# A graph layer with cosine attention: half of the symmetric cosines, each exponential used in both directions

**Trace summary.** One profiled execution on the slowest core, in us unless ns is written; L12 is line 12 of the kernel. 1 busy time (PEld: TensorE's weight loads), 2 busy tenths in 40 slices (PEclk: granted clock), 3 DMA queues, 4 the chain that ended last, 5 costly groups with the idle time before them and its releaser, 6 DMA issues.

```text
span 1844.6 us, 44781 instructions
## 1 busy us (share of the span) xinstructions
PE 1826.4 (99%) x19602; PEld 1452.8 (79%) x19602; DVE 1240.1 (67%) x1495; ACT 1273.3 (69%) x1218; POOL 1223.8 (66%) x690
## 2 busy tenths in 40 slices
PE   7999999999999999999999999999999999999999
PEld 5777777777777777777777777777778888888888
DVE  8899998888997787778777877877775111011111
ACT  7989998888888889888988998898885000000000
POOL 7998999898988888888888888888871000000000
PEclk9999999999999999999999999999999999999999
DMA  9987877799978777677777777777438554545520
GB/s 148 162 141 103 102 111 120 95 113 121 108 107 101 107 103 102 95 92 104 93 101 100 106 103 100 110 96 113 112 109 292 200 176 176 180 166 197 192 103 12
DMA packets 196760, 229.38 MB, mean 124 GB/s; under 512 B 22484, under 2 KB 169940, under 8 KB 192468
## 3 DMA queue, kind: packets, MB, share of 16 engines
q0 software_dynamic: 141440, 67.12, 46.4%
q1 hardware_dynamic: 29700, 146.29, 21.7%
q10 hardware_dynamic: 25424, 13.11, 2.6%
HBM read 352.32 MB, written 75.50 MB: 232 GB/s over the span
## 4 chain that ended last, share of the span: by engine, by line
PE 96%; ACT 2%; DVE 1%; issue 1%; DMA 0%; ACTq 0%; DVEq 0%
PE cos_ps L1051 35%; PE cos_ps L1138 13%; PE top_ps L1097 12%; PE top_ps L1105 12%; PE top_ps L1099 12%; PE top_ps L1138 12%; ACT xe L570 1%; ACT ustage L566 1%; PE cos_ps L1112 0%; PE cos_ps L1027 0%; ACT asb L499 0%; DVE xe L913 0%; DVE ptmp L665 0%; DMA asb<-x_in 0%; ACT asb L480 0%
## 5 line engine op out<-in xcount | busy, mean ns | idle before, releaser
L423 POOL TENSOR_TENSOR ustage<-xe,ustage 128x1024 f16<-128x1024 f32 x512 | 1095.1, 2141 | 162.6 <-ACT xe L570 154.7
L913 DVE TENSOR_TENSOR xe<-cos_ps,arena 128x1024 f32<-128x1024 f32 x512 | 626.4, 1224 | 218.3 <-PE cos_ps L1051 132.9
L566 ACT ACTIVATE ustage<-xe,ebias,ab 128x1024 f16<-128x1024 f32 x512 | 635.1, 1240 | 125.0 <-DVE xe L913 123.9
L570 ACT ACTIVATE xe<-xe,ebias,ab 128x1024 f32<-128x1024 f32 x512 | 628.7, 1228 | 0.5 <-POOL ustage L423 0.4
L1097 PE MATMUL top_ps<-h,ustage 128*128 128x129 f16 x4096 | 516.0, 220 | 1.0 <-ACT asb L555 0.5
L1099 PE MATMUL top_ps<-hlo,ustage 128*128 128x128 f16 x4096 | 515.3, 219 | 0.0
L1099 PEld LDWEIGHTS top_ps<-hlo,ustage 128*128 128x128 f16 x4096 | 400.8, 98 | 58.6
L1097 PEld LDWEIGHTS top_ps<-h,ustage 128*128 128x128 f16 x4096 | 400.7, 98 | 56.5 <-ACT asb L555 3.7
L1105 PE MATMUL top_ps<-h,ustage 128*128 128x129 f16 x4096 | 315.8, 220 | 2.3 <-POOL ustage L423 2.3
L846 DVE TENSOR_REDUCE top_ps<-arena 128x8 f32<-128x1024 uint16 x256 | 311.6, 1217 | 0.0
L1051 PE MATMUL cos_ps<-uT_hi 128*128 128x512 f16 x1024 | 304.7, 379 | 2.7 <-DVE uT_lo L810 1.4
(11 more groups left out here) (139 smaller groups left out, 1058.1 us busy)
## 6 DMA issues: line engine op xcount, KB each, us to landing
at_scratch<-arena SPq DMA_DIRECT2D x128, 512.0 KB, 6.0
arena<-adj_in_dram POOLq DMA_DIRECT2D x120, 512.0 KB, 11.2
arena<-at_scratch SPq DMA_DIRECT2D x26, 2048.0 KB, 8.8
xe<-at_scratch SPq DMA_DIRECT2D x6, 2048.0 KB, 8.9
arena<-adj_in_dram POOLq DMA_DIRECT2D x16, 256.0 KB, 23.4
h_scratch<-asb SPq DMA_DIRECT2D x16, 256.0 KB, 7.6
arena<-h_scratch SPq DMA_DIRECT2D x16, 256.0 KB, 6.3
ustage<-h_scratch ACTq DMA_DIRECT2D x8, 512.0 KB, 4.1
```

The lines of the kernel that those rows point to most:

```text
L423: nc.gpsimd.tensor_tensor(elo[:, n % ES, :], ef[:, n % XS, :], ehi[:, n % ES, :], ALU.subtract).then_inc(elo_done, 1)
L566: nc.scalar.activation(ehi[:, n % ES, :], xm[:, n % XS, :], ACT.Exp, bias=ebias[:, 0:1], scale=ab[:, 1:2]).then_inc(ehi_done, 1)
L570: nc.scalar.activation(ef[:, n % XS, :], xm[:, n % XS, :], ACT.Exp, bias=ebias[:, 0:1], scale=ab[:, 1:2]).then_inc(ef_done, 1)
L913: nc.vector.tensor_tensor(xm[:, n % XS, :], cos_ps[:, slot_of(n), :], at8[:, m % W, :, n % B], ALU.mult).then_inc(x_done, 1)
```

**Timings so far.**

| what | before |
| --- | --- |
| time, median of 3 | 1846.31 us |
| span of the profiled execution | 1844.6 us |
| TensorE matmul (PE) busy | 1826.4 us, 99% |
| TensorE weight load (PEld) busy | 1452.8 us, 79% |
| ScalarE (ACT) busy | 1273.3 us, 69% |
| VectorE (DVE) busy | 1240.1 us, 67% |
| GpSimd (POOL) busy | 1223.8 us, 66% |
| chain that ended last | PE 96%, ACT 2%, DVE 1%, issue 1% |

**Task.**

```python
h = jnp.maximum(_layernorm(x, axis=-1), 0.0)
# with x = h inside the layer:
deg = jnp.clip(adj.sum(axis=1), 1.0)
dis = deg ** (-0.5)
adj_norm = dis[:, None] * adj * dis[None, :]
diffusion = adj_norm @ x - x
norms = jnp.maximum(jnp.linalg.norm(x, axis=-1), COS_EPS)
sim = x @ x.T / (norms[:, None] * norms[None, :])
attn = jax.nn.softmax(beta * sim * adj, axis=1)
layer = diffusion + jax.nn.sigmoid(alpha) * (attn @ x - x)
# result
x = x + layer
```

**Modification.** For a pair of a panel and a tile that lies in an earlier panel, the cosines are made once and the exponentials are used for both directions: as they stand, and transposed. The units go from 512 to 288, in a new order; 224 of them are mirrored. Since `adj` is not symmetric, the mask can no longer stand in front of the exponential: the kernel makes exp(cosine) - exp(0) for every pair, splits it into an fp16 head and tail that lie side by side in one 32-bit word, and masks the words twice. GpSimd masks them for the own direction. For the other direction TensorE transposes the words, eight 128 x 128 blocks in 32 bits for a mirrored unit, four of them together in front of each half's cosine products, into PSUM, and VectorE masks them with the adjacency of the other direction. What masking leaves out, exp(0) times the sum over all rows of `h`, is added once at the end. VectorE now makes the tails and adds the sums of the other direction into SBUF; GpSimd takes over a first step of the row sums and much of the layer norm of later panels. The adjacency block of the other direction is partly fetched again from DRAM. The last stage has the same products.

The core of the diff; what is left out are buffers, plans of places, waits and the layer norm.

```diff
-    UNITS = PANELS * TILES
+    UNITS = []
+    BLOCKS = []
+    for g in range(CH):
+        for f in range(g):
+            first, second = (2 * g + 1, 2 * g) if (g - f) % 2 else (2 * g, 2 * g + 1)
+            BLOCKS.append((len(UNITS), g, f, first, second))
+            UNITS += [(panel, s) for panel in (first, second) for s in range(16 * f, 16 * (f + 1))]
+        BLOCKS.append((len(UNITS), g, g, 2 * g, 2 * g + 1))
+        UNITS += [(2 * g, s) for s in range(16 * g, 16 * g + 8)]
+        UNITS += [(2 * g + 1, s) for s in range(16 * g, 16 * g + 16)]
+    END = len(UNITS)
+
+    def mirrored(n):
+        return 0 <= n < END and UNITS[n][1] // PT < UNITS[n][0]
...
+    SUMS_AT = {}
+    for n in range(END):
+        plain = not mirrored(n) and not mirrored(n - 1)
+        opens = mirrored(n) and not mirrored(n - 1) and n > 0
+        SUMS_AT.setdefault(n + (2 if plain or opens else 1), []).append(n)
...
+    SLOT = []
+    for n in range(END):
+        SLOT.append(0 if n == 0 or mirrored(n) or mirrored(n - 1) or SLOT[-1] else 1)
...
+        cos_at = [banks[:, 0:2, :], banks[:, 2:4, :]]
+        turned = banks[:, 2:4, :]
+        acc_ps = banks[:, 4:7, :]
+        back_ps = banks[:, 7, :]
...
-            def rest(n):
-                pool.wait_ge(ef_done, n + 1)
-                if n >= ES:
-                    pool.wait_ge(attn_done, n - ES + 1)
-                nc.gpsimd.tensor_tensor(elo[:, n % ES, :], ef[:, n % XS, :], ehi[:, n % ES, :], ALU.subtract).then_inc(elo_done, 1)
+            def own_mask(n, half):
+                of = slice(HALF * half, HALF * (half + 1))
+                pool.wait_ge(tail_done, 2 * n + half + 1)
+                if half == 0:
+                    pool.wait_ge(at_ready, F_TURNS[F_OF[n]] + 1)
+                    if n >= 3:
+                        pool.wait_ge(own_summed, n - 2)
+                nc.gpsimd.tensor_tensor(own_words[n % 3][:, of], words[n % 2][:, of], at8[F_OF[n] % 2][:, of, UNITS[n][1] % B],
+                                        ALU.mult).then_inc(own_masked, 1)
...
+            def halve_rows(k, part):
...
+                rows = rows_words[k % RS][:, 8 * part:8 * (part + 1), :]
+
+                link(nc.gpsimd.tensor_tensor(half_sums[:, :, :], rows[:, :, 0:32], rows[:, :, 32:64], ALU.add))
+                nc.gpsimd.tensor_tensor(half_sums[:, :, 0:16], half_sums[:, :, 0:16], half_sums[:, :, 16:32], ALU.add).then_inc(half_made, 1)
...
-                nc.scalar.activation(ehi[:, n % ES, :], xm[:, n % XS, :], ACT.Exp, bias=ebias[:, 0:1],
-                                     scale=ab[:, 1:2]).then_inc(ehi_done, 1)
-                if n >= XS:
-                    act.wait_ge(elo_done, n - XS + 1)
-                nc.scalar.activation(ef[:, n % XS, :], xm[:, n % XS, :], ACT.Exp, bias=ebias[:, 0:1],
-                                     scale=ab[:, 1:2]).then_inc(ef_done, 1)
+            def exponential(n, of):
+                nc.scalar.activation(cos_at[SLOT[n]][:, of, :], cos_at[SLOT[n]][:, of, :], ACT.Exp, bias=ebias[:, 0:1],
+                                     scale=ab[:, 1:2]).then_inc(exp_done, 1)
+
+            def head(n, half):
+                if half == 0 and n >= 2:
+                    if mirrored(n - 2):
+                        act.wait_ge(turned_done, 2 * MIRROR[n - 1])
+                if n >= 2:
+                    act.wait_ge(own_masked, 2 * (n - 2) + half + 1)
+                nc.scalar.activation(halves16(words[n % 2])[:, HALF * half:HALF * (half + 1), 1], cos_at[SLOT[n]][:, half, :], ACT.Identity,
+                                     bias=cneg).then_inc(head_done, 1)
...
+                if mirrored(n):
+                    for half in range(2):
+                        act.wait_ge(cos_done, 2 * n + half + 1)
+                        exponential(n, slice(half, half + 1))
+                        exps[0] += 1
+                        act.wait_ge(exp_done, exps[0])
+                        head(n, half)
+                else:
+                    act.wait_ge(cos_done, 2 * n + 2)
+                    exponential(n, slice(0, 2))
+                    exps[0] += 1
+                    act.wait_ge(exp_done, exps[0])
+                    head(n, 0)
+                    head(n, 1)
...
-                nc.vector.tensor_tensor(xm[:, n % XS, :], cos_ps[:, slot_of(n), :], at8[:, m % W, :, n % B], ALU.mult).then_inc(x_done, 1)
+            def tail(n, half):
+                dve.wait_ge(head_done, 2 * n + half + 1)
+                w = halves16(words[n % 2])[:, HALF * half:HALF * (half + 1), :]
+                nc.vector.scalar_tensor_tensor(out=w[:, :, 0], in0=cos_at[SLOT[n]][:, half, :], scalar=cneg, in1=w[:, :, 1],
+                                               op0=ALU.add, op1=ALU.subtract).then_inc(tail_done, 1)
+
+            def back_mask(n, half):
+                m = MIRROR[n]
+                j = PAIR_OF[n]
+                s = UNITS[n][1]
+                dve.wait_ge(turned_done, 2 * m + half + 1)
...
+                nc.vector.tensor_tensor(back_words[m % 2][:, of].rearrange("p (b i) -> p b i", b=B),
+                                        turned[:, half, :].rearrange("p (b i) -> p b i", b=B), mask, ALU.mult).then_inc(back_masked, 1)
+
+            def add_back(n):
+                m, s = MIRROR[n], UNITS[n][1]
+                dve.wait_ge(back_summed, m + 1)
...
+                return nc.vector.tensor_tensor(asb[:, s, 0:P + 1], back_ps[:, 0:P + 1], asb[:, s, 0:P + 1], ALU.add)
...
+            for n in range(END + 3):
...
+                if mirrored(n - 1):
+                    back_mask(n - 1, 0)
+                    back_mask(n - 1, 1)
...
+                if n < END:
+                    tail(n, 0)
+                if mirrored(n - 2):
+                    ins = add_back(n - 2)
...
+                if n < END:
+                    tail(n, 1)
+                if n - 1 in SUMS_H:
+                    sum_halves(*SUMS_H[n - 1])
+                if n in TURN_AT:
+                    turn(TURN_AT[n])
...
+            def turn_word(n, t):
+                return nc.tensor.transpose(turned[:, t // 4, P * (t % 4):P * (t % 4 + 1)], words[n % 2][:, P * t:P * (t + 1)], ident32[:, :])
...
+                for half in range(2):
...
+                    if last_in:
+                        pe.wait_ge(tail_done, 2 * last_in[-1] + half + 1)
...
+                    if behind:
+                        pe.wait_ge(tail_done, 2 * (n - 1) + half + 1)
...
+                        if MIRROR[n - 1]:
+                            pe.wait_ge(back_masked, 2 * (MIRROR[n - 1] - 1) + half + 1)
+                        for t in range(4):
+                            last = turn_word(n - 1, 4 * half + t)
+                        last.then_inc(turned_done, 1)
+                        nc.tensor.matmul(to[:, half, :], uT_hi[:, own], uT_hi[:, at], start=True, stop=False, skip_group_check=True)
+                        nc.tensor.matmul(to[:, half, :], uT_hi[:, own], uT_lo[:, at], start=False, stop=False, skip_group_check=True)
+                        nc.tensor.matmul(to[:, half, :], uT_lo[:, own], uT_hi[:, at], start=False, stop=True, skip_group_check=True).then_inc(cos_done, 1)
...
+            def back_sums(n):
...
+                for t in range(PT):
...
+                    nc.tensor.matmul(back_ps[:, 0:P + 1], w[:, of, 1], h1[:, source, 0:P + 1], start=(t == 0), stop=False, skip_group_check=True)
+                    nc.tensor.matmul(back_ps[:, 0:P], w[:, of, 1], hlo[:, source, :], start=False, stop=False, skip_group_check=True)
+                    last = nc.tensor.matmul(back_ps[:, 0:P + 1], w[:, of, 0], h1[:, source, 0:P + 1], start=False, stop=(t == PT - 1),
+                                            skip_group_check=True)
+                last.then_inc(back_summed, 1)
+
+            for n in range(END + 2):
+                if n < END:
                     cosines(n)
+                if mirrored(n - 2):
+                    back_sums(n - 2)
+                for m in SUMS_AT.get(n, ()):
+                    own_sums(m)
```

More of the change, by code:

```diff
@@ new lines, in gnn_block_kernel @@
+    END = len(UNITS)
+    def mirrored(n):
+        return 0 <= n < END and UNITS[n][1] // PT < UNITS[n][0]
+    MIRROR = [sum(mirrored(m) for m in range(n)) for n in range(END + 1)]
+    RUNS = []
+    for n, (panel, s) in enumerate(UNITS):
+        if n == 0 or UNITS[n - 1][0] != panel:
+            RUNS.append((panel, n))
+    RUN_OF = {n: max(r for r, (_, n0) in enumerate(RUNS) if n0 <= n) for n in range(END)}
+    RUN_END = [n0 for _, n0 in RUNS[1:]] + [END]
+    COPIED = [r for r, (panel, _) in enumerate(RUNS) if panel not in [p for p, _ in RUNS[:r]]]
@@ new lines, in gnn_block_kernel @@
+    ADDED = [r for r in range(len(RUNS)) if r not in COPIED]
+    COPY_OF = {RUNS[r][0]: i for i, r in enumerate(COPIED)}
+    SUMS_AT = {}
[6 more added lines that the diff above has]
+        SLOT.append(0 if n == 0 or mirrored(n) or mirrored(n - 1) or SLOT[-1] else 1)
+    ORDER = []
```

(161 more changed lines are left out.)

1263 lines of the change are left out of this document (602 added, 661 removed), and 5 rows, old and new, of the table HSTATS.

**Outcome.** New time over old: 1.0298, so slower.

The changed kernel takes 1901.42 us (median of 4 runs, 1900.7 to 1902.45) against 1846.31 us: 1.0298 times as long, 95% interval 1.0284 to 1.0313. It is 55 us slower. The profiled execution spans 1899.7 us.

What follows compares the result with a forecast made beforehand. The prediction took TensorE to bound the units, with VectorE close behind: 1154 us for mirrored and 186 for plain units make 1340; with the head of 30 and last stage of 445, 1815 us. It predicted 1812 us, range 1765 to 1870.

Steps and rivals of the forecast that it cites:

- TensorE's work: In the units: 291 us of cosine products go, 197 us of transposes return; 1278 us, about 92 us less than before.
- the allowance for waiting: In the units, for hand-overs and bunched word transposes: 5.15 us per mirrored unit, 2.9 per plain one, 1340 us together.
- 3.7 us a unit: GpSimd's work in a mirrored unit: two masks of 1.12 us, two short integer additions and DMA issues.
- feared VectorE for its amount of work: In mirrored units VectorE comes close behind TensorE: about 4.8 us a unit against TensorE's 4.94.
- The prediction's way to the other side: Hand-over between four engines, VectorE late, sets 5.6 us per mirrored unit: 1915 us, slower; chance of slower 0.21.
- The last stage and its start: After the units: the last stage of 445 us, which TensorE fills, was said to stay.

**Why the prediction failed.**

The forecast was faster, 1812 us (its terms add up to 1815); the kernel took 1901 us. Idle time below is what TensorE's own work leaves of the distances between units, with what it loses at the lower clock.

**TensorE's work was sized rightly.** The prediction said that 291 us of cosine products go, 197 us of word transposes come, and that all units then cost TensorE 1278 us. The trace gives 1268 us for the 287 distances between the 288 units, and a mirrored unit that follows another takes 4.89 us where 4.94 were said. With the word transposes left out of 217 of the 224 mirrored units the kernel took 1796.79 us, 105 us less: their cost is real and lies on the path.

**The step that failed is the allowance for waiting.** It gave 5.15 us to each mirrored unit and 2.9 us to each plain one, 62 us in all over TensorE's own 1278. Measured were 137 us over 1268. From a mirrored unit to the next unit it was 5.19 us, of which 4.85 are TensorE's work; from a plain one 3.86 us, of which 2.89 are work (the first plain units behind mirrored ones still take some of their products). So a mirrored unit lost 0.34 us where 0.21 were allowed, and a plain one 0.98 us where 0.22 were. Of the 137 us, 88 are in the four blocks in which 8 plain, 8 mirrored and 8 plain units follow each other, and 25 in the 32 mirrored units behind the first of these; the last 64 mirrored units of the longest run of them lost 2.2 us.

**The main cause is GpSimd, to which the prediction gave 3.7 us a unit and no delay.** That figure fits under the 4.94 us of a mirrored unit; it was never set against the 2.68 us of a plain one. Beside its two masks (1.286 us each on average, 1.12 were said) GpSimd has there a load to issue (0.93 us) and a piece of the row sums (0.84 + 0.46 us), 4.62 us from unit to unit; in other places eight dependent operations on 8 numbers take 2.16 us. In 15 us around one change from plain to mirrored units (427 to 442 us) GpSimd was busy for 14.77 us and TensorE for 9.35.

**VectorE passes the delay on.** It takes its instructions in order, and a short reduction that needs GpSimd's piece stands ahead of a transpose of the adjacency and the tails. At one change it stood 2.81 us for that piece, and TensorE then 3.63 us for the tails. The prediction had feared VectorE for its amount of work, about 4.8 us a unit; in a long stretch of mirrored units it was busy for 274 of 330 us, about 4.1 us a unit, and TensorE waited for it for 1.8 us in all.

What shows it: without the halved pieces of the row sums the kernel took 1852.41 us and TensorE's idle time fell from 137 to 88 us; without most of the small operations for the later norms it took 1865.18 us, with 101 us idle; without both, 1829.45 us, with 65 us idle, below the 1846.31 us of before; with less masking in plain units besides, 1814.03 us and 51 us idle. So 137 - 51 = 86 us of the idle time go with GpSimd's work and VectorE's wait for it, more than the whole loss of 55 us. The pieces left out had also cost VectorE 0.41 us each; but with nothing left out, giving VectorE alone 52 of the 236 pieces, those near the changes, brought 1882.32 us, 19 us less, though VectorE then had more to do.

**What stays open** are the last 51 us. TensorE waits there for VectorE's tails for 25 us, most of it when mirrored units begin, behind a chain of product, exponential, head and tail, and for GpSimd's masks for 7.8 us. 15 us of the 51 are in the first 24 units. No run changed that chain.

**The prediction's way to the other side came near in time only.** It had 1915 us, by 5.6 us for every mirrored unit with VectorE late. In fact 4.89 us were kept in most, and the time was lost at the changes between the two kinds of unit, through GpSimd.

**The clock takes a part of the idle time.** Before, TensorE was granted 2.4 GHz throughout the units. After, between the first and the last cosine product, it was granted 1.2 GHz in 12 stretches, 53.3 us together, the first of which was under way when the units began. In the stretch from 438.0 to 441.4 us, which came after TensorE had stood idle for 3.63 us, its sums were 0.11 us apart instead of 0.06. At half the rate 53.3 us can cost 27 us at most. With the row sums and the norm operations left out these stretches were 25.6 us, and with less masking besides 10.2 us, so most of this part follows from the waits and is no cause of its own. The Trainium skill's page "TensorE: Matmul & The Clock Gate", Part 1, has the clock depend on how busy TensorE has been; the trace agrees in that the stretches at 1.2 GHz lie at the changes and in the first units, and none where the units take 4.89 us in a row.

**The last stage and its start took 9.1 us more** (3.8 + 4.3 + 1.0), where the forecast had no change. Its products are the same, but VectorE's casts and subtractions ahead of them ran beside additions of GpSimd, which before had nothing to do there. The groups of VectorE between 1440 and 1462 us, and of GpSimd, then two of these casts and TensorE's first products of the stage:

```profile
L1119 DVE TENSOR_TENSOR uT_hi<-arena,uT_hi 128x512 f16<-128x512 f32 x5 | 11.0, 2196 | 0.2
L1118 DVE CAST uT_hi<-arena 128x512 f16<-128x512 f32 x6 | 10.5, 1750 | 0.0
```

```profile
L679 POOL TENSOR_TENSOR asb<-asb,all_h 128x1032 f32<-128x1032 f32 x8 | 19.6, 2487 | 2.5 <-DVE asb L993 2.5
```

```profile
1440.77 0.42 DVE L1118 CAST uT_hi<-arena 128x512 f16<-128x512 f32 x1
...
1443.74 2.41 DVE L1118 CAST uT_hi<-arena 128x512 f16<-128x512 f32 x1
```

```profile
1443.96 9.26 PE L1305 MATMUL banks<-uT_hi,arena 128*128 128x256 f16 x64 [4.51 <-DVE uT_hi L1119]
1453.74 3.67 PE L1305 MATMUL banks<-uT_hi,arena 128*128 128x256 f16 x32 [0.52 <-DVE uT_hi L1119]
1458.68 3.56 PE L1305 MATMUL banks<-uT_hi,arena 128*128 128x256 f16 x31 [1.27 <-DVE uT_hi L1119]
```

The first cast ran before GpSimd's additions began at 1441.08 us and took 0.42 us, a later one 2.41 us. Before, with GpSimd idle, the same subtraction took 692 ns and the same cast 528 ns, and TensorE waited 0.5 us in all for them. Of the 4.3 us between the first and the last product, 1.8 are the two later waits; about 2.2 are the clock, which was granted at 1.2 GHz from the first of these products to 1448.33 us, after the wait of 4.51 us. No run left GpSimd's additions out. The first cosine product starts 3.5 us later than before: TensorE waits 3.82 us there for VectorE's part of the unit vectors, 1.44 before. No run looked into that.

**What to carry to other kernels.**

Hold each engine's work against the pace of every kind of unit, not against an average unit: what is hidden behind 4.9 us is not hidden behind 2.7 us. Saved products are worth their time only where TensorE stays the last to finish; before such a change, ask which engine is handed the new steps, and keep chores (row sums, load issues, chains on a few numbers) away from the places where unit kinds change. An instruction that waits for another engine does not belong ahead of the instructions that TensorE needs, when engines take theirs in order.

**What the runs showed of the hardware that was not expected.**

Some VectorE instructions that touch only SBUF took over three times as long beside GpSimd's: a cast of 512 columns 1750 ns instead of 528, a subtraction 2196 ns instead of 692, beside additions of 2487 ns. Not all do: the transpose of 128 x 1024 words took 1.23 us inside a pair of GpSimd's masks (at 434.86 us of the kernel after), and 1234 ns on average before. The Trainium skill's page "SBUF — State Buffer", section "SBUF: two separate sides", says that VectorE and GpSimd arbitrate for a shared pair of ports as for an exclusive lock, which VectorE's instructions need in a 2-port mode or with two SBUF inputs. The trace agrees: the subtraction has two SBUF inputs and the transpose one, and the mask that VectorE takes out of PSUM with one SBUF input took 679 ns beside GpSimd's masks, less than its 692 ns subtraction of before.

For the same mask of 128 x 512 the two engines' rows stand side by side: 679 ns on VectorE (one input from PSUM), 1286 ns on GpSimd, 1.9 times as long. The page "GPSIMD Engine Reference" of the Trainium skill, section "Performance versus the Vector engine", has 1.96 for a two-input addition of 2048 fp32 columns, so this trace agrees.

On TensorE at 2.4 GHz 32-bit transposes of 128 x 128 in a row start 0.11 us apart (eight in 0.88 us), and small operations of GpSimd on 8 numbers that depend on each other take 0.2 us each and start 0.29 us apart.
